# Six changes joined: GpSimd splits in pieces, value products by key block, biases later, transfers by first use, TensorE fillers, taps in two sums

## The edit

- Pieces: GpSimd's splits of the expert weights and its diagonal weights are made in several short instructions each.
- Values: the products with the values go over all heads' 128-row blocks first, then over all 64-row blocks.
- Biases: two additions of GpSimd move behind other work of it.
- Transfers: the first convolution's pointwise weights and layer 1's query and key weights go out first, the rest of both later.
- Fillers: TensorE runs matmuls without a use before some of its waits.
- Taps: VectorE's tap sums go into two tensors in turn, added at the end; its zero fills move behind one copy, and another copy moves to ScalarE.

```diff
+FILL_FIRST, FILL_TAPS, FILL_AFTER = 4, 4, 5
+PIECE = 256
 # TensorE, tokenizer
+            def busy(bank, n):
+                for _ in range(n):
+                    nc.tensor.matmul(PS[:, bank, 0:256], ident_bf[:], ident_bf[:].unsqueeze(1).to_broadcast([128, 2, 128]), start=True, stop=True)
             def taps(r):
+                if r == 3:
+                    busy(7, FILL_TAPS)
...
             def after(r, banks):
+                busy(banks[1], FILL_AFTER)
                 pe.wait_ge(dw_ready, 2 * r + 2)
...
             taps(0)
-            pe.wait_ge(ld_pw, 16)
+            pe.wait_ge(ident_made, 1)
+            busy(1, FILL_FIRST)
+            pe.wait_ge(ld_pw_first, 16)
             pe_text_heads(pe, 0, 0, 2)
             after(0, (0, 1))
+            pe.wait_ge(ld_pw, 16)
             taps(1)
...
             pe.wait_ge(qt_ready, GROUPS)
+            busy(3, FILL_AFTER)
 # TensorE, pe_mix
-            for j in range(GH):
-                pair = GH // 2 * g + j // 2
-                for c, rows_ in ((1, slice(64, 128)), (2, slice(0, 128))) if j % 2 else ((0, slice(0, 128)), (1, slice(0, 64))):
+            for whole in (True, False):
+                for j in range(GH):
+                    pair = GH // 2 * g + j // 2
+                    c = (2 if j % 2 else 0) if whole else 1
+                    rows_ = slice(0, 128) if whole else slice(64, 128) if j % 2 else slice(0, 64)
 # ScalarE, tokenizer: after the first two gelus it does the copy of xT that VectorE did
 # VectorE, tokenizer: the copy of xh before the zero fills of qa, qh, ka; then
-                ch.link(nc.vector.tensor_scalar(out, grid_rows(pad, tap_at(0)), col(C_DW + 18 * r), None, ALU.mult))
-                for t in range(1, 9 - PE_TAPS):
-                    ch.link(nc.vector.scalar_tensor_tensor(out=out, in0=grid_rows(pad, tap_at(t)), scalar=col(C_DW + 18 * r + t),
-                                                           in1=out, op0=ALU.mult, op1=ALU.add))
+                for t in range(2):
+                    ch.mark(nc.vector.tensor_scalar(two[t], grid_rows(pad, tap_at(t)), col(C_DW + 18 * r + t), None, ALU.mult))
+                for t in range(2, 9 - PE_TAPS):
+                    dve.wait_ge(dvec, ch.n - 1)
+                    ch.mark(nc.vector.scalar_tensor_tensor(out=two[t % 2], in0=grid_rows(pad, tap_at(t)), scalar=col(C_DW + 18 * r + t),
+                                                           in1=two[t % 2], op0=ALU.mult, op1=ALU.add))
+                ch.hold()
+                ch.link(nc.vector.tensor_tensor(out, out, other, ALU.add))
 # transfers
-                sp.dma_start(w_pw[0:HC], a["w_pw"][0:HC]).then_inc(ld_pw, 16)
-                sp.dma_start(w_qk[:], a["w_qk"]).then_inc(ld_at, 16)
+                sp.dma_start(w_pw[0:HC, 0], a["w_pw"][0:HC, 0]).then_inc(ld_pw_first, 16)
+                sp.dma_start(w_qk[:, 0:2], a["w_qk"][:, 0:2]).then_inc(ld_at, 16)
+                sp.dma_start(w_pw[0:HC, 1:], a["w_pw"][0:HC, 1:]).then_inc(ld_pw, 16)
...
+                sp.dma_start(w_qk[:, 2:4], a["w_qk"][:, 2:4]).then_inc(ld_at_second, 16)
 # GpSimd
-                    for slots, c in ((slice(0, 9), 9), (slice(9, 9 + PE_TAPS), 9 - PE_TAPS)):
+                    for slots, c in ((slice(0, 3), 9), (slice(3, 6), 12), (slice(6, 9), 15), (slice(9, 9 + PE_TAPS), 9 - PE_TAPS)):
...
-                ch.link(nc.gpsimd.tensor_copy(w1_hi[:], w1_raw))
+                for c in pieces(0, E * FF):
+                    ch.link(nc.gpsimd.tensor_copy(w1_hi[:, c], w1_raw[:, c]))
...
-                ch.link(nc.gpsimd.tensor_tensor(w1_lo[:], w1_raw, w1_hi[:], ALU.subtract))
+                for c in pieces(0, E * FF):
+                    ch.link(nc.gpsimd.tensor_tensor(w1_lo[:, c], w1_raw[:, c], w1_hi[:, c], ALU.subtract))
 # w1_rest likewise in pieces; w2_parts by two of the six blocks of an expert
...
+                for u in range(NL):
+                    pool_deviation(pool, ch, u)
                 pool.wait_ge(mean_psum, 1)
                 nc.gpsimd.tensor_tensor(xn[:], xn[:], row(R_BO, 3), ALU.add).then_inc(resb_ready, 1)
-                nc.gpsimd.tensor_tensor(h1[:], h1[:], row(R_L2B, 3), ALU.add).then_inc(resb_ready, 1)
-                for u in range(NL):
-                    pool_deviation(pool, ch, u)
...
-                for e in range(1, E):
+                second_weights(1)
+                nc.gpsimd.tensor_tensor(h1[:], h1[:], row(R_L2B, 3), ALU.add).then_inc(resb_ready, 1)
+                for e in range(2, E):
                     second_weights(e)
```

More of the change, by code:

```diff
@@ L230, in build @@
             pads = {n: tsb(f"pad_{n}", [HC, 2, CELLS + 2 * GUARD]) for n in ("loc", "glob")}
+            dwb = tsb("dwb", [HC, CELLS])
             dwo = [tsb(f"dwo{i}", [HC, 2, CELLS]) for i in range(2)]
@@ L287, in build @@
         PS = ctx.enter_context(nc.psum_tensor("PS", [128, 8, 512], F32))
-        ld_chan, ld_early, ld_haar, ld_x, ld_pl, ld_pg, ld_pw, ld_text, ld_rows, ld_late, ld_at, ld_v, ld_out, ld_w1, ld_rest, ld_w2, ld_pw_bias, ld_v_bias = (
-            sem(f"ld_{n}") for n in "chan early haar x pl pg pw text rows late at v out w1 rest w2 pw_bias v_bias".split())
-        zeroed, keys_zeroed, diag_made, gate_made = (sem(n) for n in "zeroed keys_zeroed diag_made gate_made".split())
+        ld_chan, ld_early, ld_haar, ld_x, ld_pl, ld_pg, ld_pw, ld_text, ld_rows, ld_late, ld_at, ld_v, ld_out, ld_w1, ld_rest, ld_w2, ld_pw_bias, ld_v_bias, ld_pw_first, ld_at_second = (
+            sem(f"ld_{n}") for n in "chan early haar x pl pg pw text rows late at v out w1 rest w2 pw_bias v_bias pw_first at_second".split())
+        zeroed, keys_zeroed, diag_made, gate_made, ident_made = (sem(n) for n in "zeroed keys_zeroed diag_made gate_made ident_made".split())
         loc_psum, haar_psum, xh_ready, glob_psum = (sem(n) for n in "loc_psum haar_psum xh_ready glob_psum".split())
@@ L574, in pe_front_second @@
             pe_turn(pe)
+            pe.wait_ge(ld_at_second, 16)
             for h in range(2):
@@ L699, in pe_mix @@
                 pe.wait_ge(o_ready, GROUPS * s + g)
-            for j in range(GH):
-                pair = GH // 2 * g + j // 2
-                for c, rows_ in ((1, slice(64, 128)), (2, slice(0, 128))) if j % 2 else ((0, slice(0, 128)), (1, slice(0, 64))):
+            for whole in (True, False):
[3 more added lines that the diff above has]
+                    rows_ = slice(0, 128) if whole else slice(64, 128) if j % 2 else slice(0, 64)
                     ins = nc.tensor.matmul(PS[HW * j:HW * j + HW, PV_BANK, T * b:T * b + T], va[rows_, b, c, pair, :],
-                                           turned[rows_, pair, c, PSTART_AT[b]:PSTART_AT[b] + T], start=(b == 0 and c == j % 2), stop=(c == 1 + j % 2),
+                                           turned[rows_, pair, c, PSTART_AT[b]:PSTART_AT[b] + T], start=(b == 0 and whole), stop=not whole,
                                            skip_group_check=True)
@@ L863, in act_tokenizer @@
                                          bias=col(bias, h)).then_inc(pad_ready, 1)
+                if src is loc_psum:
+                    act.wait_ge(xt_psum, 1)
+                    for b in range(BC):
+                        ins = nc.scalar.copy(xT[0:HC, 0:2 * T2].rearrange("p (h j) -> p h j", h=2)[:, :, T * b:T * b + NTXT],
+                                             PS[0:HC, 6, 0:2 * BC * NTXT].rearrange("p (h b j) -> p h b j", h=2, b=BC)[:, :, b, :])
+                    ins.then_inc(xt_ready, 1)
             zero_keys(4, 6)
@@ L1092, in dve_tokenizer @@
             dve_scaled(dve, 0, lambda i: h0[:, i, :], lambda i: xn[:, i, :], range(BC), xn_ready)
+            dve.wait_ge(haar_psum, 2)
+            nc.vector.tensor_copy(xh[:, 3:6, :], PS[:, 1, 0:3 * NPOS].rearrange("p (k c) -> p k c", k=3)).then_inc(xh_ready, 1)
             dve.wait_ge(poolc, 1)
@@ L1101, in dve_tokenizer @@
             ins.then_inc(keys_zeroed, 1)
[L1102 to L1108, removed]
             dve.wait_ge(ld_chan, 16)
@@ L1116, in depthwise @@
                 pad, out = PAD_OF[r][:, 0, :], grid_rows(dwo[r % 2][:, 0, :], 0)
-                ch.link(nc.vector.tensor_scalar(out, grid_rows(pad, tap_at(0)), col(C_DW + 18 * r), None, ALU.mult))
-                for t in range(1, 9 - PE_TAPS):
-                    ch.link(nc.vector.scalar_tensor_tensor(out=out, in0=grid_rows(pad, tap_at(t)), scalar=col(C_DW + 18 * r + t),
-                                                           in1=out, op0=ALU.mult, op1=ALU.add))
+                other = grid_rows(dwb[:], 0)
+                two = (out, other)
+                for t in range(2):
[6 more added lines that the diff above has]
+                ch.link(nc.vector.tensor_tensor(out, out, other, ALU.add))
                 dve.wait_ge(taps_psum, 2 * r + 1)
@@ L1514, in _ @@
                 pool.wait_ge(ld_early, 16)
+                nc.gpsimd.tensor_copy(ident_bf[:], ident).then_inc(ident_made, 1)
                 for r in range(NCONV):
```

(31 more changed lines are left out.)

## The computation

```python
def dwconv(x, wd, wp, bp):                       # 3x3 depthwise, then 1x1
    return conv(conv(x, wd, pad=1, groups=192), wp, bp)
loc = dwconv(gelu(conv(x, pl_w, pl_b, stride=16)), ...)
g = gelu(conv(wavelet_packet(x), pg_w1, pg_b1))  # 4-level Haar, 768 channels on a 7x7 grid
glob = conv(gelu(dwconv(g, ...)), pg_w2, pg_b2)
h = (1.0 - gate) * loc + gate * glob             # gate = 0.5 * (tanh(alpha) + 1)
h = relu(dwconv(h, f1...)); h = relu(dwconv(h, f2...)); h = dwconv(loc + h, f3...)
h = concatenate([cls, layernorm(tokens of h), txt], axis=1)
# layer 1: attention over layernorm(h), the diagonal masked for all tokens but the first
attn = softmax(where(mask, -inf, q @ k.T * scale))
h = h + (attn @ v) @ w_proj + b_proj
# layer 2: attention with z-scored logits, then 4 experts of width 768, the best 2 per token
s = layernorm(h)
probs = softmax(gamma * zscore(Q @ K.T * hd ** -0.5))
x = layernorm(s + (probs @ V) @ Wo.T + bo)
ff = sum over e of combine[e] * (relu(x @ W1[e] + b1[e]) @ W2[e] + b2[e])
return h + layernorm(x + ff)
```

## Where the time went without the edit

| what | value |
|---|---|
| measured time, median of 3 | 260.18 us (259.67 to 261.36) |
| the profiled execution's own time | 258.82 us |
| span of the profiled core | 257.0 us, 3622 instructions |
| TensorE busy | 202.6 us (79%), 1250 matmuls |
| VectorE busy | 158.1 us (61%) |
| ScalarE busy | 122.6 us (48%) |
| GpSimd busy | 88.2 us (34%) |
| chain that ended last, by engine | PE 62%, DVE 22%, ACT 10%, DMA 3% |
| its first lines | PE L704 10%, PE L803 9%, PE L780 8%, DVE L1221 7% |
| first logits, TensorE idle before them | 13.2 us, ended by the casts of L1221 |
| two casts of L1221 (32x100) at 77.73 us, GpSimd idle | 0.41 us |
| three scalings of L1164 at 123.59 us, GpSimd idle | 0.96 us |
| first text queries, TensorE idle before them | 2.1 us, at 20.4 to 22.5 us |

### One profiled run, no edit

One profiled execution on the slowest core, in us unless ns is written; L12 is line 12 of the kernel. 1 busy time (PEld: TensorE's weight loads), 2 busy tenths in 40 slices (PEclk: granted clock), 3 DMA queues, 4 the chain that ended last, 5 costly groups with the idle time before them and its releaser, 6 DMA issues.

```text
span 257.0 us, 3622 instructions; the slowest of 8 cores (249.3 to 257.0 us)
## 1 busy us (share of the span) xinstructions
PE 202.6 (79%) x1250; PEld 152.8 (59%) x1250; DVE 158.1 (61%) x350; ACT 122.6 (48%) x339; POOL 88.2 (34%) x109
## 2 busy tenths in 40 slices
PE   0694999965037599989979878987994799999990
PEld 0693988834025466445758756543351599899990
DVE  0479646646978955243665897577159963436645
ACT  1461374777003563441235997785022357566521
POOL 4299432549965200000210553465039700000000
PEclk9998558999559689999956967999799799999999
DMA  6999900000012450000000000000000000000001
GB/s 138 269 219 304 325 34 0 4 0 1 0 15 110 155 212 3 0 3 0 1 0 1 3 0 0 3 0 1 3 0 0 0 1 3 0 0 3 0 0 43
DMA packets 2875, 11.91 MB, mean 46 GB/s; under 512 B 419, under 2 KB 1290, under 8 KB 2410
## 3 DMA queue, kind: packets, MB, share of 16 engines
q1 hardware_dynamic: 2272, 11.33, 14.7%
q10 hardware_dynamic: 586, 0.36, 0.6%
HBM read 11.41 MB, written 0.27 MB: 45 GB/s over the span
## 4 chain that ended last, share of the span: by engine, by line
PE 62%; DVE 22%; ACT 10%; DMA 3%; issue 3%; SPq 0%; DVEq 0%
PE PS L704 10%; PE PS L803 9%; PE PS L780 8%; DVE key_parts L1221 7%; PE PS L659 4%; PE PS L618 4%; PE PS L415 3%; DMA haar<-in_haar 3%; PE PS L481 3%; PE PS L720 3%; ACT probs L990 2%; DVE dwo L1119 2%; PE PS L422 2%; PE PS L535 2%; ACT turned L1015 2%
## 5 line engine op out<-in xcount | busy, mean ns | idle before, releaser
L618 PE MATMUL PS<-key_parts,qa 128*128 128x356 f32 x48 | 20.2, 464 | 16.8 <-DVE key_parts L1221 13.2
L704 PE MATMUL PS<-turned,va 128*32 128x178 f32 (+1 forms) x192 | 26.6, 342 | 2.3 <-issue 1.5
L659 PE MATMUL PS<-early,probs 128*128 128x128 f32 (+1 forms) x108 | 20.0, 301 | 6.7 <-ACT probs L990 4.3
L1304 DVE TENSOR_TENSOR qh<-hid,qa 128x370 fp32r<-128x370 f32 x24 | 13.1, 545 | 19.5 <-ACT hid L1068 15.8
L1237 DVE TENSOR_REDUCE mx<-PS 128x2 f32<-128x356 f32 x36 | 18.7, 522 | 10.1 <-PE PS L623 7.3
L1065 ACT ACTIVATE qa<-PS,late 128x370 fp32r<-128x370 f32 x24 | 13.7, 571 | 21.4 <-PE PS L803 21.4
L1000 DVE COPY turned<-PS 128x384 f32<-128x384 f32 (+1 forms) x27 | 14.4, 537 | 13.0 <-PE PS L659 13.0
L1221 DVE CAST key_parts<-kl 32x100 fp32r<-32x100 f32 (+1 forms) x24 | 21.6, 902 | 0.3
L1244 POOL TENSOR_TENSOR zfactor<-zfactor,half_power 128x2 f32<-128x2 f32 x18 | 12.9, 714 | 25.5 <-ACT turned L1015 25.3
L618 PEld LDWEIGHTS PS<-key_parts,qa 128*128 128x128 f32 x48 | 10.3, 234 | 17.7 <-issue 17.6
L659 PEld LDWEIGHTS PS<-early,probs 128*128 128x128 f32 (+1 forms) x108 | 13.4, 155 | 12.4 <-issue 9.7
(11 more groups left out here) (234 smaller groups left out, 507.4 us busy)
## 6 DMA issues: line engine op xcount, KB each, us to landing
w<-in_w SPq DMA_DIRECT2D x1, 2304.0 KB, 10.0
w<-in_w SPq DMA_DIRECT2D x1, 1536.0 KB, 23.2
w<-in_w_rest SPq DMA_DIRECT2D x2, 768.0 KB, 14.8
w_qk<-in_w_qk SPq DMA_DIRECT2D x1, 1152.0 KB, 19.0
w_pw<-in_w_pw SPq DMA_DIRECT2D x1, 864.0 KB, 15.2
rows<-in_rows SPq DMA_DIRECT2D x1, 768.0 KB, 19.6
pl_cols<-in_pl_cols SPq DMA_DIRECT2D x1, 576.0 KB, 9.3
pg_cols<-in_pg_cols SPq DMA_DIRECT2D x1, 576.0 KB, 11.5
```

Source lines behind the costliest of these rows:

```text
L618: ins = nc.tensor.matmul(by_head(bank), q[:, ZW * g + o:ZW * g + o + 128], keys, start=(q is qa and b == still[0][0]), stop=(s == 1 and q ...
L659: ins = nc.tensor.transpose(PS[:, bank, 128 * c:128 * c + n], probs[0:n, u % PRING].rearrange("p j t -> p (j t)")[:, 128 * c:128 * c + 128 ...
L704: ins = nc.tensor.matmul(PS[HW * j:HW * j + HW, PV_BANK, T * b:T * b + T], va[rows_, b, c, pair, :], turned[rows_, pair, c, PSTART_AT[b]:P ...
```

## On the chip

New time over old: 0.8535, so faster.

The changed kernel took 222.0 us (median of 6 runs, 221.5 to 223.93) beside 260.12 us for the kernel before: ratio 0.8535, 95% interval 0.8481 to 0.8589. That is 38.1 us less, where 29 were forecast. Medians here are over all runs of a kernel, and leaving out the disturbed ones moves none by more than 0.2 us; one of them, at 355.94 us beside 233.44 to 234.12, is the profiled execution of the kernel with the old order of the value products, and its trace is not read.

The account below looks back on a forecast made before the run. VectorE standing still behind long GpSimd instructions, and elsewhere TensorE, were taken to bound the kernel. The terms 10 + 2 + 2 + 3 + 8 + 5 - 1 = 29 us gave 231 us, range 223 to 241.

Parts of the forecast that it names:

- Long GpSimd instructions hold up VectorE, and pieces end that: Before the first logits: four casts and the operation before them cost about 3 us instead of 13; minus 10, minus 2 later.
- no VectorE operation can wait longer than one piece: VectorE beside GpSimd's splits: with pieces, the longest wait is one piece, by estimate 6.67/12, or 0.56 us.
- A change of row size ends a run of side-by-side matmuls: Value products: different column groups run side by side until row size changes; five groups become two, 2.1 to 0.9 us each.
- About 8 of the 14 us of the products reach the end: Twelve value products save 14 us of TensorE; about 8 reach the end, since ScalarE bounds part of the second layer.
- The pieces of the second expert weights, 3 us: Second-layer expert weights split in pieces: the three scalings of 3.40 us and the split after them lose about 3 us.
- The later bias additions, 2 us: VectorE's subtraction of 3.34 us beside GpSimd costs about 1.1 without the bias additions there: minus 2 us.
- The tokenizer, 5 us less 1 for the moved zero fills: Fillers, earlier transfers and two tap sums save 5 us in the tokenizer; zero fills ahead of first taps give back about 1.

## Review

### Why the prediction was wrong in its size and right in its direction

The main causes, by undoing one part at a time in the changed kernel of 222.0 us: the order of the value products is worth 11.9 us (233.92 without it), the pieces of the first expert weights 11.3 (233.3), those of the second 5.3 (227.3), the later biases 3.4 (225.4). Together 31.9 of 38.1 us. The zero fills of the tokenizer, which the change moved behind a copy, cost 8.8 us (213.16 with the fills first). By difference, and only so far as the parts add up, 15 us remain for the fillers, transfers, tap sums and diagonal pieces of the tokenizer and for what the parts do together; these were not run one by one and their shares stay open.

- Long GpSimd instructions hold up VectorE, and pieces end that: right in the main. 12 us were forecast, 10 for the first logits and 2 for the stall behind them; whole splits cost 11.3, with four casts at 11.63 us again instead of 1.76, but by the medians over the cores 10.85 of it lies before the first logits and 0.5 behind, so the total came out by two errors that cancel. The step that no VectorE operation can wait longer than one piece, 0.56 us by estimate, does not hold: the pieces of the subtract took 0.82 us on average, and in the tokenizer a tap product that elsewhere takes 0.26 us took 1.97, while three pieces of GpSimd went by in 1.93. The Trainium skill (SBUF — State Buffer, Who interferes with whom) says that VectorE shares its second pair of ports with GpSimd, and that with a VectorE instruction in a two-port mode whoever issues first holds that pair for the whole instruction while the other is blocked. The traces agree: with whole splits a subtract of 6.67 us that started 0.19 us earlier held the first cast for 6.54 us, where the shortest such cast took 0.19; in which mode the cast ran is not seen in them.
- A change of row size ends a run of side-by-side matmuls: right, and shown. With 128-row and 64-row blocks alternating a product took 2.93 us in seven groups, with like blocks together 0.88 in two, head by head 2.1 in five. The Trainium skill (TensorEngine Tiling (Array Packing), Key Properties) says that changing the tiling mode drains TensorE and that different tiles can run in parallel; the traces agree, 0.42 us for a group of two, four or, at 0.44, eight matmuls.
- About 8 of the 14 us of the products reach the end, since ScalarE bounds part of the second layer: this step failed. Putting the old order back cost 11.9 us. With alternating blocks, where six products are 12.3 us longer, layer 1 became 11.9 us longer and layer 2 10.35, so at most some 2 us were absorbed in layer 2. The stretch of layer 2 in which ScalarE is the busiest, 16.10 us before and after the change, holds no product; the six products of the layer lie in the stretch after it, with TensorE busy 24.00 of 27.30 us before the change, and that one became 7.1 us shorter.
- The pieces of the second expert weights, 3 us: mis-sized, 5.3. Not only the three scalings wait (3.41 us with whole splits against 1.57), but the copy behind them (1.37 against 0.53) and the splits up to the experts.
- The later bias additions, 2 us: the cost of the clock was left out. Early additions cost 3.4 us (2.5 by the ratios to the kernel before). The delay of 2.35 us leaves TensorE idle for 2.0, and the granted clock in the stretch after it was 0.58 (0.58 to 0.86 on the eight cores) with the additions early and 1.00 (over 9 us) with them late, so the queries took 3.10 us instead of 1.66.
- The tokenizer, 5 us less 1 for the moved zero fills: this step failed, 1.75 came. The zero fills behind the copy were priced at 1 us. They met GpSimd's short diagonal instructions, took 8.5 us instead of 3.4, left TensorE idle for 4.4 us and then at a clock of 0.53 for 5. With the fills first the image queries come at 49.55 us, 9.1 earlier than before the change: the rest of the tokenizer's changes together are worth 9.1 instead of 5, and the joined kernel hid it.

Against the forecast the products gave 3.9 us more, the second weights 2.3 and the biases 1.4, while the first logits with their stall gave 0.7 less and the tokenizer 2.25 less. That is 4.65 us of the 9.1 that were missed; some 4.5 come from no part that was undone alone and stay open. That 222.0 us lies only 1 us below the range of 223 to 241 is luck: the misplaced fills hid 8.8 us.

### What to carry to other kernels

Where VectorE and GpSimd work at the same time, look for VectorE instructions that last many times their usual length, and cut the GpSimd instruction beside them into pieces, or let VectorE's own block of work start first; here that was worth 11.3 and 5.3 us in two places, and the wrong order cost 8.8 in a third. Matmuls on part of the array are sorted by shape, all of one row size before the next, so that different column groups run side by side. A joined change is taken apart after it has won: one of its parts was losing 8.8 us.

### What was not expected of the hardware

- The order in which the two engines start decides who waits, even for a row of short instructions. Six zero fills took 2.72 us when VectorE began its block ahead of GpSimd, and 5.43 when GpSimd's 288-column instructions were already running. In the first case it was GpSimd that waited: with the fills first a cast took 1.38 us instead of 0.29, and in the kernel before an 864-column multiply, begun 0.17 us after the fills, took 4.70 us instead of 1.65.
- A group of side-by-side matmuls takes nearly the same 0.42 us with one head (two matmuls), two heads (four) or four heads (0.44, eight): here the group costs, not the matmul.
- An idle stretch of 2.0 us before the keys of layer 2 was followed by a granted clock of 0.58 over the next 12 us, near the lower of its two levels (1.2 of 2.4 GHz), with TensorE busy 12.15 of 12.20; one of 4.4 us in the tokenizer by 0.53 over 5 us. In the first case a delay of 2.35 us at the keys had become 4.9 at the last value product.
